# Fused cross-attention and memory-gate kernel: other bank map, earlier statistics and later gate-weight turn in the last batch

## The edit

The last batch gets a side-bank map of its own, drawn from its own list up to the last turned maxima (`R`, pair 7); items behind that keep the old map. The statistics of batches 0, 1 and 2 move from behind the V products of pairs 2, 3 and 4 to behind those of pairs 2, 2 and 3, and GpSimd's reciprocal root of them from its fifth pair's sums to its fourth's. The normalised tokens of batches 0 and 1 are made after the fold of pair 4 instead of pair 5, those of batch 2 stay at pair 5. The first half of W1's split moves from behind GpSimd's sums of pair 3 to those of pair 2. The gate weights are turned between the V and D products of pair 6 instead of ahead of that pair's V products (and of VectorE's fold). No arithmetic changes.

```diff
-LAST_EXTRAS = {("A", 2): "s.0", ("A", 3): "s.1", ("A", 4): "s.2", ("A", 5): "n.0 n.1 n.2", ("F", 5): "z.0 z.1",
-               ("U", 6): "d.0 d.1", ("R", 7): "w.0", ("S", 7, 6): "h.0.0 h.0.1 g.0.0 g.0.1", ("A", 7): "h.1.0 e.0.0 e.0.1",
+LAST_EXTRAS = {("A", 2): "s.0 s.1", ("A", 3): "s.2", ("A", 4): "n.0 n.1", ("A", 5): "n.2", ("F", 5): "z.0 z.1",
+               ("U", 6): "d.0 d.1", ("A", 6): "w.0", ("S", 7, 6): "h.0.0 h.0.1 g.0.0 g.0.1", ("A", 7): "h.1.0 e.0.0 e.0.1",
                ("D", 7): "z.2 g.1.0 h.1.1 g.1.1", ("F", 7): "d.2 e.1.0 e.1.1"}
...
-    def side_banks():
+    def side_banks(order):
         table, n = {}, 0
-        for item in BODY:
+        for item in order:
...
-    BANK = side_banks()
+    BANK = side_banks(BODY)
+
+
+    LAST_BANKS = side_banks(LAST[:LAST.index(("R", PAIRS - 1))])
...
     def bank_of(order, item):
-        return FIRST_BANKS.get(item, BANK[item]) if order is FIRST else BANK[item]
+        own = FIRST_BANKS if order is FIRST else LAST_BANKS if order is LAST else BANK
+        return own.get(item, BANK[item])
...
-            FF_PIECES = {3: (0, (0, 1)), 4: (0, (2, 3)), 6: (1, (0, 1)), 7: (1, (2, 3))}
+            FF_PIECES = {2: (0, (0, 1)), 4: (0, (2, 3)), 6: (1, (0, 1)), 7: (1, (2, 3))}
...
-                    if not next_batch and j == 4:
+                    if not next_batch and j == 3:
                         pool.wait_ge(S["ff_var"], BATCH - 1)
```

More of the change, by code:

```diff
@@ L666, in attention @@
                         upto(act, "ot_ready", b, n)
-                        nc.scalar.copy(od[:, :], aux[BANK[("A", n)]]).then_inc(S["od_in"], 1)
+                        nc.scalar.copy(od[:, :], aux[bank_of(order, ("A", n))]).then_inc(S["od_in"], 1)
                     elif kind == "S":
@@ L958, in attention @@
                         else:
-                            pair = aux_pair[BANK[item] // 2]
+                            pair = aux_pair[bank_of(order, item) // 2]
                         nc.vector.tensor_reduce(mx[:, t, :, c], pair[:, :, 0:min(c1, KEYS) - c0],
@@ L995, in attention @@
                             last = nc.vector.scalar_tensor_tensor(
-                                xs[:, b, t, :], aux[BANK[("O", n)]][:, t * DIM:(t + 1) * DIM], gates[:, 0:1],
+                                xs[:, b, t, :], aux[bank_of(order, ("O", n))][:, t * DIM:(t + 1) * DIM], gates[:, 0:1],
                                 xs[:, b, t, :], ALU.mult, ALU.add)
@@ L1374, in attention @@
                         upto(pe, "acc_ready", b, n + 1)
-                        bank = aux[BANK[("A", n)]]
+                        bank = aux[bank_of(order, ("A", n))]
                         for h in range(2):
```

## The computation

```python
# layer 0
qn = layernorm(x, ln_q_g, ln_q_b)
q = qn @ Wq * 64 ** -0.5
k, v = split(media @ Wkv)                      # media: 4 x 1601 x 128
sim = einsum('bhid,bhjd->bhij', q, k)          # masked with media_mask
out = einsum('bhij,bhjd->bhid', softmax(sim), v)
x = x + tanh(attn_gate) * (out @ Wo)
h = layernorm(x, ln_ff_g, ln_ff_b)
x = x + tanh(ff_gate) * (gelu(h @ W1) @ W2)
# layer 1
memory_proj = memory @ W_mem.T                 # memory: the same media
attn = softmax(x @ memory_proj.T / sqrt(256))
memory_context = attn @ memory_proj
gate = sigmoid(concat(x, memory_context) @ W_gate.T + b_gate)
out = rmsnorm(x + gate * memory_context, norm_w)
```

## Where the time went without the edit

| | |
|---|---|
| median of 3 runs | 861.2 us (860.52 to 861.25) |
| the profiled execution's own time | 861.04 us |
| its span in the trace | 859.2 us |
| granted TensorE clock, mean | 0.998 |
| TensorE busy | 822.5 us (96%) |
| VectorE busy | 615.8 us (72%) |
| ScalarE busy | 465.2 us (54%) |
| GpSimd busy | 419.3 us (49%) |

### Its profile

How to read it: one execution, slowest core, us unless ns; L and a number is a source line. 1 busy time by engine, 2 the same in 40 slices (tenths; PEclk the granted TensorE clock), 3 DMA queues, 4 the chain that set the end, 5 groups by cost and what they waited for, 6 DMA issues and landing times.

```text
span 859.2 us, 18530 instructions
## 1 busy us (share of the span) xinstructions
PE 822.5 (96%) x7905; PEld 695.9 (81%) x7905; DVE 615.8 (72%) x992; ACT 465.2 (54%) x727; POOL 419.3 (49%) x205
## 2 busy tenths in 40 slices
PE   4999999999999999999999999999999999998986
PEld 3787888888888888888888888888888778997775
DVE  6956789867657888677578986775787756445375
ACT  4755665657446656575366665753555552125352
POOL 2445565655625656556256565562588685000001
PEclk9999999999999999999999999999999999999999
DMA  9100001000000010000000000000100500000201
GB/s 280 31 2 2 2 2 39 2 2 2 2 1 2 2 39 2 2 2 2 1 2 2 2 1 2 2 2 1 50 2 2 169 2 1 2 1 1 77 1 49
DMA packets 20560, 16.81 MB, mean 20 GB/s; under 512 B 1008, under 2 KB 19456, under 8 KB 20480
## 3 DMA queue, kind: packets, MB, share of 16 engines
q1 hardware_dynamic: 20192, 15.38, 6.0%
q10 hardware_dynamic: 288, 0.27, 0.1%
HBM read 14.59 MB, written 1.05 MB: 18 GB/s over the span
## 4 chain that ended last, share of the span: by engine, by line
PE 76%; DVE 12%; POOL 5%; ACT 4%; issue 2%; DMA 1%; ACTq 0%; POOLq 0%; DVEq 0%
PE psum L1357 20%; PE psum L375 17%; PE psum L1371 15%; PE psum L1326 6%; PE psum L1282 4%; POOL acc L491 3%; PE psum L1386 3%; PE psum L1147 3%; PE psum L1221 2%; DVE mx L960 2%; DVE ot L990 2%; DVE k_lo L949 1%; PE psum L1377 1%; ACT v L658 1%; PE psum L1212 1%
## 5 line engine op out<-in xcount | busy, mean ns | idle before, releaser
L491 POOL TENSOR_TENSOR acc<-acc,ring 128x1024 f32<-128x1024 f32 x128 | 306.9, 2398 | 18.7 <-POOL acc L486 0.5
L960 DVE TENSOR_REDUCE mx<-psum 128x2 f32<-128x800 f32 (+2 forms) x256 | 245.3, 989 | 83.6 <-PE psum L1326 71.8
L675 ACT ACTIVATE ring<-psum 128x1024 f32<-128x1024 f32 x192 | 196.9, 1026 | 65.7 <-PE psum L1357 59.4
L486 POOL TENSOR_TENSOR acc<-ring 128x1024 f32<-128x1024 f32 x32 | 76.6, 2394 | 255.5 <-ACT ring L675 255.5
L1371 PE MATMUL psum<-ring,v 128*64 128x256 f32 (+1 forms) x1664 | 186.7, 381 | 1.8
L1371 PEld LDWEIGHTS psum<-ring,v 128*64 128x64 f32 (+1 forms) x1664 | 116.6, 137 | 60.8 <-DVE k_lo L949 3.9
L1357 PE MATMUL psum<-nm,maskrow 64*128 64x256 f32 (+1 forms) x832 | 123.9, 294 | 0.6 <-ACT ring L675 0.6
L1357 PE MATMUL psum<-q_hi,k_hi 64*128 64x256 f32 (+1 forms) x832 | 117.2, 278 | 0.0
L1357 PE MATMUL psum<-q_lo,k_hi 64*128 64x256 f32 (+1 forms) x832 | 116.9, 277 | 0.0
L1357 PE MATMUL psum<-q_hi,k_lo 64*128 64x256 f32 (+1 forms) x832 | 116.8, 277 | 0.0
L667 ACT COPY od<-psum 128x512 f32<-128x512 f32 x32 | 18.8, 586 | 158.5 <-PE psum L1377 158.5
(11 more groups left out here) (164 smaller groups left out, 1473.5 us busy)
## 6 DMA issues: line engine op xcount, KB each, us to landing
nat<-in_ctx_dram SPq DMA_DIRECT2D x7, 768.0 KB
w<-in_L_xattn_W_dram SPq DMA_DIRECT2D x2, 1024.0 KB, 6.2
wo<-in_L_xattn_Wo_dram SPq DMA_DIRECT2D x1, 1024.0 KB, 10.3
out_dram<-t_res SPq DMA_DIRECT2D x8, 128.0 KB, 1.7
mask<-in_mask_BxS_bk_dram SPq DMA_DIRECT2D x4, 200.1 KB, 7.2
nat<-in_ctx_dram SPq DMA_DIRECT2D x2, 384.0 KB, 7.2
ring<-in_L_xattn_Wkv_dram SPq DMA_DIRECT2D x2, 384.0 KB, 6.8
wq<-in_L_xattn_Wq_dram SPq DMA_DIRECT2D x1, 768.0 KB, 7.3
```

What stands on the lines that cost most here:

```text
L486: nc.gpsimd.tensor_tensor(acc[:, :, :, :], ring[:, 0, :, :, :], ring[:, 1, :, :, :], ALU.add)\
L491: nc.gpsimd.tensor_tensor(acc[:, :, :, :], acc[:, :, :, :], ring[:, g, :, :, :], ALU.add)\
L675: nc.scalar.activation(ring[:, g, :, :, :], score_set[m % 2].rearrange("p (h i q) -> p h i q", h=2, i=2), ACT.Exp).then_inc(S["p_ready"], 1)
L960: nc.vector.tensor_reduce(mx[:, t, :, c], pair[:, :, 0:min(c1, KEYS) - c0], axis=AX.X, op=ALU.max).then_inc(S["m_max"], 1)
```

## Measured

The kernel needs nearly the same time, 0.26% less.

The changed kernel takes 859.03 us (median of 18 runs, 858.26 to 859.68), the kernel before 861.11 us (18 runs, 860.34 to 861.89); the ratio is 0.9974, 95% interval 0.9968 to 0.9981, so it is faster, by 2.08 us between the medians and by 0.26% (2.2 us) by the ratio. The profiled span went from 859.2 to 857.3 us.

What follows compares the result with a forecast made beforehand. TensorE racing VectorE's maxima and GpSimd's sums with VectorE's fold bounds the last batch; only TensorE's short idles can be won. 1.2 + 0.65, about 1.85 us, off 861.2 gives 859.3 us, range 857.9 to 860.8.

Steps and rivals of the forecast that it cites:

- The bank map: Before two phases' key projections: TensorE's 0.65 us waits for a maximum vanish, giving about 0.6 + 0.6 us.
- GpSimd's root and weight splits move into idle time, worth nothing beyond this: On GpSimd in the last batch: moving root and weight splits gains nothing beyond the 0.65 us counted for statistics and tokens.
- The tokens: Between fold and next maxima: two normalisations left instead of six (2.02 us), counted with the statistics as 0.65 us.
- The gate weights: Before the seventh V products: 1.0 us of turning falls into the 1.36 us wait for the fold, itself gaining nothing.
- The rest of the chain: Behind the D products, through TensorE and ScalarE to the end: keeps the shift of about 1.85 us.
- the way to a slower kernel: Late evictions make products wait about 0.5 us in each of four phases, nothing won: 863.2 us; slower given 0.06.

## Looking back

### Why the prediction held in its total and missed in one step

Words used below: the attention goes over pairs of heads, one phase each, and the phase of pair 4 is measured from the D products of pair 3 to those of pair 4; the fold is VectorE's last step on GpSimd's sums of a phase; the D products are the four TensorE matmuls that need the fold, once per phase; the root is GpSimd's reciprocal root of the statistics, the split is its division of the weights W1 into high and low parts; and the tokens are VectorE's normalisations for the feed-forward part, two for each batch.

**Main cause of the outcome.** The kernel became about 2.1 us faster (medians 861.11 and 859.03 us; ratio 0.9974, 0.9968 to 0.9981; forecast 859.3 us). The last batch's own bank map removes two waits of TensorE for a maximum, 0.65 us each; moving the first half of W1's split, and statistics and root, keeps VectorE and GpSimd out of the way of that gain; and making four of six normalisations a phase earlier removes a third wait, 0.63 us. None of these carries the whole. By the distance between the D products of pairs 2 and 6, the bank map alone gained 0.35 us, everything else without it 0.63 us, both together 2.22 us. Added one after the other: bank map 0.35; moving the first split of W1 to pair 2 another 0.79 (1.14); statistics and root a pair earlier another 0.52 (1.66, with the gate weights' turn, which is worth nothing; 0.42 of it in the phase of pair 5 and 0.15 in that of pair 6); two of three batches' tokens a pair earlier another 0.56 (2.22). These shares hold for this order only: without the bank map the split's move gained 0.14 us, and all moves together no more than the tokens' wait. The timed ratios are 0.9994 with the bank map alone, 0.9985 with the split moved too, 0.9985 with only the tokens as before, and 0.9974 in all. Their intervals, about 0.0009 to either side, overlap from one step to the next, and the step of 0.52 us does not show in them at all; each single step rests on the trace of one execution. Statistics and root were moved together only, so which of the two gives the 0.52 us stays open.

**The bank map: right, but with a condition that was missed.** The prediction took both 0.65 us waits as won, since with the new map the projection takes the bank of a maximum that is read out 1 us earlier. The waits did vanish. But with the map alone only the phase of pair 3 got shorter (19.71 to 19.00 us); that of pair 4 stayed at 20.63 us (20.72 before), and that of pair 5 grew from 19.17 to 19.51 us. A third, small wait was overlooked: between the first key projection and the V products of pair 5 (4.71 us before, 666.70 to 671.41) it is 4.54 us after (665.52 to 670.06). It goes with the map: 4.55 us with the bank map alone, 4.70 us with all but the bank map. The old map put the first value projection of that phase on the bank of the last maximum, the new one does not.

**The failed step: "GpSimd's root and weight splits move into idle time, worth nothing beyond this".** With the bank map in place they, and the statistics that the root needs, were worth 0.79 + 0.52 = 1.31 of the 2.22 us, in two ways.
- Before the change, GpSimd's split of W1 ran while VectorE did the statistics behind pair 3 (first the rows before the change, then those after it):

```profile
637.13 1.27 POOL L475 TENSOR_TENSOR w_lo<-w,w_hi 128x512 fp32r<-128x512 f32 x1
637.36 1.07 DVE L767 TENSOR_SCALAR var<-mv 128x2 f32<-128x2 f32 x1
638.34 4.81 DVE L960 TENSOR_REDUCE mx<-psum 128x2 f32<-128x804 f32 x5
```

```profile
637.63 0.17 DVE L771 TENSOR_SCALAR var<-mv 128x2 f32<-128x2 f32 x1
637.87 4.82 DVE L964 TENSOR_REDUCE mx<-psum 128x2 f32<-128x804 f32 x5
```

The last operation of the statistics, an addition over 128x2 values, took 1.07 us there and 0.17 us where no such split ran, and ended at 638.43 us, with GpSimd's subtraction (637.13 + 1.27 = 638.40). At the old pace this cost 0.12 us at most (20.72 and 20.60 us from pair 3 to 4), as the next maxima could start 1.05 us after the D products of pair 3 (637.18 + 1.05 = 638.23) and started at 638.34: with only the split moved, the kernel took 861.0 us against 861.21. Once the bank map brought the scores for them about 0.7 us earlier, the stall ate just that: the maxima started 1.82 us after the D products of pair 3 (636.54 to 638.36) instead of 1.05 us without the split there (636.67 to 637.72), and TensorE waited 0.75 us. Moving the split on top of the bank map brought the phase of pair 4 from 20.63 to 19.91 us. So an idle engine's work was not free: it was in another engine's way. The Trainium skill, page "SBUF — State Buffer", section "Who interferes with whom", has the rule for it: VectorE and GpSimd share a pair of ports as an exclusive lock, and whoever issues second "fully blocks"; it names `tensor_scalar` among the operations that can take the pair when their operands meet the conditions. The traces agree with that rule: in all eight of them together the short operation met GpSimd's subtraction 12 times, was issued second each time, and ended 0.02 to 0.03 us after it. That the ports are what holds it back is the skill's account; what the runs here show is that the stall goes where the split goes.
- Behind pair 4, root and second split took 5.15 us on GpSimd (657.45 to 662.60 us) and the sums of pair 5 started in the same moment (three rows of the kernel before, then the changed kernel's sums):

```profile
657.45 1.33 POOL L498 TENSOR_TENSOR rstd<-var,mhalf 128x6 f32<-128x6 f32 x1 [2.91 <-DVE var L767]
661.36 1.29 POOL L475 TENSOR_TENSOR w_lo<-w,w_hi 128x512 fp32r<-128x512 f32 x1
662.60 2.39 POOL L486 TENSOR_TENSOR acc<-ring 128x1024 f32<-128x1024 f32 x1
```

```profile
661.40 2.40 POOL L490 TENSOR_TENSOR acc<-ring 128x1024 f32<-128x1024 f32 x1 [0.61 <-ACT ring L679]
```

The trace before gave that as no wait, because the exponential of the scores that they also need came at the same time: the sums start 4.70 us after the D products of pair 4, and 4.67 us after them with all but the bank map, where GpSimd was idle and waited for the exponential. With TensorE earlier, this chain becomes the limit: the D products of pair 5 waited 0.34 us for the fold with the bank map alone, 0.26 us with the first split moved as well, and not at all with statistics and root a pair earlier, where GpSimd is idle 0.61 us before those sums.

**The tokens: right.** The prediction counted 0.65 us for four normalisations fewer between the fold of pair 5 and the maxima of pair 7. With all six put back behind the fold of pair 5 the distance of pairs 5 to 6 was 19.35 instead of 18.75 us and TensorE waited 0.63 us; the kernel took 859.93 us.

**The gate weights: right that they gain nothing.** The prediction said that the turn falls into the wait for the fold and gains nothing, since the fold sets the D products. With the turn put back alone the kernel took 858.89 us against 859.03, and the D products of pair 6 moved 0.04 us (694.43 and 694.47). But the turn does not fill the wait, which is about as long in both orders (1.38 and 1.25 us): the V products start as much earlier, so TensorE only does the same two pieces of work in another order.

**The rest of the chain: right.** What is won by the D products of pair 6 (2.22 us by distance) arrives at the end: the remainder takes 160.13 us before and 160.16 us after. The products that wait for late evictions, which the prediction named as the way to a slower kernel, did not come: between 596 and 735 us TensorE's waits for ScalarE's exponentials are 0.6 and 0.6 us in both kernels.

**The size.** 1.85 us forecast against 2.22 by the trace: 0.60 for the phase of pair 3 as said; 0.81 instead of 0.6 for that of pair 4, of which the split moved alone gives 0.12; 0.18 unforeseen for that of pair 5; 0.63 instead of 0.65 for that of pair 6. The total came near with a wrong account of who earned it: the sum was that of TensorE's own idles, and these could be added only since the other moves were in the same change. That this gap in the reasoning left no mark on the total is luck: the terms of the bank map in that sum, 1.2 us, stand against 0.35 us that the bank map gained alone.

### What to carry to other kernels

A wait of TensorE in a trace is not yet a gain: ask what the next engine would be doing if TensorE came that much earlier, and look for chains that today end at the same moment with no wait shown. Look out for short operations that last several times their usual time and end with an instruction of another engine; such a stall hides until the path in front of it gets faster. Judge parts of a change in pairs as well as alone: here 0.35 and 0.63 us alone made 2.22 us together. Filling a wait that another engine sets gains nothing, if the filler only changes places with work of the same engine.

### What the runs showed of the hardware

The stall is in the length of VectorE's operation, not in idle time before it, so the list of waits did not show it. It moved with the split and was not removed: in the changed kernel it falls on the statistics behind pair 2, where VectorE has room. VectorE's and GpSimd's operations there:

```profile
615.74 1.27 POOL L479 TENSOR_TENSOR w_lo<-w,w_hi 128x512 fp32r<-128x512 f32 x1
...
617.65 1.28 POOL L479 TENSOR_TENSOR w_lo<-w,w_hi 128x512 fp32r<-128x512 f32 x1
```

```profile
615.97 1.07 DVE L771 TENSOR_SCALAR var<-mv 128x2 f32<-128x2 f32 x1
...
618.02 0.94 DVE L771 TENSOR_SCALAR var<-mv 128x2 f32<-128x2 f32 x1
618.87 4.80 DVE L964 TENSOR_REDUCE mx<-psum 128x2 f32<-128x804 f32 x5
```

Both end with GpSimd's subtraction: 617.04 and 617.01, 618.96 and 618.93. The two statistics under the split still cost about 0.1 us: pairs 2 to 3 take 19.11 us in the changed kernel and 19.00 us where the split runs there too but with the statistics of one batch only. It works the other way too: GpSimd's cast at 655.80 us, issued just after VectorE began to normalise four tiles (655.66 to 657.03), lasts 1.70 us, and 0.61 us in the kernel that makes no tokens there. This costs nothing, as GpSimd is idle 0.61 us before its next sums. The maxima, which read PSUM, kept their length beside GpSimd's sums all along (0.98 to 1.00 us for all 40 between 596 and 722 us).
